# Bias rows of two expert layers: the gate or mask and the rows split into high and low parts, stacked over partitions, and multiplied in the round format instead of plain fp32

## The chip, the cores and the metric

The kernel runs on one core of a Trainium2 chip. The metric is the device time of one execution in microseconds (us). Five engines matter: TensorE (PE; its weight loads are PEld), VectorE (DVE), ScalarE (ACT), GpSimd (POOL) and SyncE (SP), which issues DMAs. Each runs its own program, and semaphores order them.

## The reference, cut to what matters

Six residual blocks follow one another on 128 tokens (2 batches of 64) of width 256: cross-attention, self-attention and a feed-forward layer with eight gated "task" experts (level 0), then cross-attention, a Mamba block with a memory, and a feed-forward layer in which each token is routed to one of eight experts (level 1). The two feed-forward layers hold the bias rows that are spoken of here:

```
# level 0: every expert counts, weighted by a gate g of one value per batch and expert
g = (relu(x @ gate_w1.T + gate_b1) @ gate_w2.T + gate_b2).mean(axis=1)
mW1 = W1 + einsum('be,efh->bfh', g, TW1);  mb1 = b1 + g @ Tb1
mW2 = W2 + einsum('be,ehf->bhf', g, TW2);  mb2 = b2 + g @ Tb2
out = gelu(x @ mW1.T + mb1) @ mW2.T + mb2
# level 1: one expert for each token
idx = argmax(x @ Wr + br)
out = gate * (gelu(x @ W1[idx] + b1[idx], exact) @ W2[idx] + b2[idx])
```

## The kernel before, in words

**Arithmetic.** The large products run in the round format (float32r in the code). An operand is written once as its high part (a cast) and once as its low part (value minus high part), and three products, high x high, high x low and low x high, are added in PSUM (`TERMS`). Small products are plain fp32; in the trace one such product stands as two weight loads and two matmuls.

**The feed-forward layers.** Expert e has a unit of 128 x 2048 for its first layer (`f1e0`.. at level 0, `m1e0`.. at level 1) and one for its second (`f2e0`.., `m2e0`..); level 0 has plain weights `f1b` and `f2b` besides. A unit is handled in two halves of 1024 columns. The high parts of the weights are made by ACT (`keep_w_hi`, line 587), the low parts by DVE (704 columns of a half, line 883) and POOL (320 columns, line 534; both for most halves), into four slots. ACT may refill a slot when PE has used the half in it, and PE waits for both low parts of a half before it multiplies it (`split_products`). In the first layer a half takes 6 products of 512 columns (line 1553), in the second 12 of 256 columns (line 1600). At level 0 the activations are scaled by the gate for each expert first: high part by ACT (line 720), low part by DVE (line 1053), an expert ahead of its weights.

**The bias.** `gtok` holds the gates of a token (8, and a one for the plain bias). PE turns it, ACT copies it to `GT` (9 rows x 128 tokens), and PE multiplies `GT` with 9 rows of `bias_rows` in plain fp32: two products of 512 columns ahead of the last expert's first layer (`layer1`, line 1545), and one of 256 columns after `f2b` (line 1608), whose end is signalled as `y_ps`. At level 1 `MASKT` (8 rows of zeros and ones) takes its place, at lines 1545 and 1860. The 9 rows of level 0 are loaded by a DMA on POOL's queue at line 550, the 8 rows of level 1 by one on SP's queue at line 507, once `y_ps` has come.

**Between the layers.** ACT applies Gelu to the two banks of hidden values (line 598, after a table load), PE turns them (line 1584), ACT writes their high part (line 601) and DVE their low part (line 890), and PE starts the second layer. After each expert's second layer DVE adds its output to `x` (lines 1065, 1067; 1265, 1268).

**POOL.** Its program is a loop over nine small powers for the norms (line 542), each of which waits for DVE. What stands in the body behind power n is done between power n and power n + 1: in n = 0 the DMAs of the context, in n = 4 the low parts of level 0's weights, in n = 5 the first four halves of level 1's (high and low), in n = 8 the other low parts.

## Time and profile before

| what | value |
|---|---|
| median of 3 runs | 496.59 us (495.06 to 496.73) |
| the profiled execution | 494.71 us, of which the span from first to last instruction is 492.9 us |
| busy in the span | PE 467.9 us (95%), DVE 267.8 (54%), ACT 238.4 (48%), POOL 109.7 (22%) |
| granted TensorE clock, mean | 0.99 |

Times of the trace count from the start of the span. A matmul's duration overlaps its neighbours', since PE works in a pipeline; what a product costs is read from the distance between two starts. "Idle before" is the time that an engine stood still ahead of an instruction, and the arrow names whose end released it. Level 0's feed-forward layer lies at 258 to 323 us of the span, level 1's cross-attention at 325 to 387, and level 1's feed-forward layer at 434 to 490.

### The profile page before, as it was taken

The page shows a single profiled execution, that of the slowest core. Times are in us where ns is not written, and L with a number is a line of the kernel's source. Part 1 is how long each engine was busy: PE and PEld are TensorE (multiplying, and loading weights), DVE is VectorE, ACT ScalarE, POOL GpSimd, SP SyncE. Part 2 cuts the span into 40 slices and gives each one's busy share as a digit, 9 for nine tenths or more (in the row PEclk, how much of TensorE's full clock was granted, in tenths as well). Part 3 has the DMA queues.
Part 4 walks back from the last instruction along what each step waited for, and adds up shares of the span by engine and source line. Part 5 has one row for each costly group of instructions (what it writes and reads, how often), then busy time and mean ns, then how long its engine had stood idle before and what let it go on. Part 6 is the DMA issues. An engine that isn't in the chain of part 4 may idle for free.

```text
span 492.9 us, 8751 instructions
## 1 busy us (share of the span) xinstructions
PE 467.9 (95%) x3642; PEld 399.5 (81%) x3642; DVE 267.8 (54%) x459; ACT 238.4 (48%) x419; POOL 109.7 (22%) x101
## 2 busy tenths in 40 slices
PE   8998999999999999999988999998999899889997
PEld 7887989898988899999765659984666798778697
DVE  2657131444255232320465989947577466469897
ACT  2576333355254241521135867814788262237772
POOL 1121000010000000000201848964000000019695
PEclk9999999999999999999999999996999999999999
DMA  8925300025000200000496999950000093164000
GB/s 286 404 96 160 162 0 1 1 75 182 1 1 0 86 1 1 1 1 1 162 424 257 300 348 418 410 246 1 2 1 1 3 396 127 76 255 173 0 1 12
DMA packets 13079, 62.53 MB, mean 127 GB/s; under 512 B 1295, under 2 KB 3727, under 8 KB 7280
## 3 DMA queue, kind: packets, MB, share of 16 engines
q1 hardware_dynamic: 11024, 54.27, 29.0%
q0 software_dynamic: 2016, 7.70, 4.4%
q8 instruction: 29, 0.48, 0.4%
q14 instruction: 10, 0.08, 0.1%
HBM read 61.84 MB, written 0.13 MB: 126 GB/s over the span
## 4 chain that ended last, share of the span: by engine, by line
PE 79%; DVE 8%; ACT 5%; POOL 3%; issue 3%; DMA 1%; SPq 0%; DVEq 0%; ACTq 0%; POOLq 0%
PE W L1406 19%; PE W L1362 15%; PE W L1553 9%; PE W L1600 7%; PE W L1640 4%; PE W L1673 4%; PE W L1379 3%; PE W L1285 2%; PE W L1690 2%; POOL w_lo L534 2%; PE W L1428 2%; POOL small L542 1%; PE W L1623 1%; PE W L1545 1%; PE W L1469 1%
## 5 line engine op out<-in xcount | busy, mean ns | idle before, releaser
L1406 PE MATMUL W<-probs_turned_hi,ctx_split_hi 128*128 128x256 f32 x256 | 72.8, 285 | 2.5 <-issue 2.5
L1406 PE MATMUL W<-probs_turned_hi,ctx_split_lo 128*128 128x256 f32 x256 | 72.4, 283 | 0.0
L1406 PE MATMUL W<-probs_turned_lo,ctx_split_hi 128*128 128x256 f32 x256 | 72.4, 283 | 0.0
L542 POOL TENSOR_TENSOR small<-small,const 128x1 f32<-128x1 f32 (+2 forms) x9 | 6.6, 730 | 241.9 <-DVE small L989 122.1
L918 DVE TENSOR_TENSOR probs_turned_lo<-W,probs_turned_hi 128x512 fp32r<-128x512 f32 x32 | 20.6, 686 | 65.2 <-ACT probs_turned_hi L645 65.2
L1406 PEld LDWEIGHTS W<-probs_turned_hi,ctx_split_hi 128*128 128x128 f32 x256 | 49.1, 192 | 3.7 <-issue 3.3
L1600 PE MATMUL W<-w_hi,acts 128*128 128x256 f32 x272 | 49.9, 285 | 1.0 <-DVE acts L890 1.0
L534 POOL TENSOR_TENSOR w_lo<-arena,w_hi 128x320 fp32r<-128x320 f32 x32 | 42.1, 1331 | 34.1 <-ACT w_hi L587 33.9
L883 DVE TENSOR_TENSOR w_lo<-arena,w_hi 128x704 fp32r<-128x704 f32 (+1 forms) x36 | 46.1, 1319 | 6.3 <-ACT w_hi L587 5.8
L1406 PEld LDWEIGHTS W<-probs_turned_lo,ctx_split_hi 128*128 128x128 f32 x256 | 49.1, 192 | 0.2
L1406 PEld LDWEIGHTS W<-probs_turned_hi,ctx_split_lo 128*128 128x128 f32 x256 | 49.1, 192 | 0.0
L664 ACT ACTIVATE pbuf<-W,small 128x1024 f32<-128x1024 f32 x16 | 17.9, 1116 | 59.5 <-DVE small L938 59.5
L534 POOL TENSOR_TENSOR w_lo<-ctxmem,w_hi 128x320 fp32r<-128x320 f32 (+1 forms) x30 | 45.9, 1546 | 2.7 <-ACT w_hi L587 2.1
L1553 PE MATMUL W<-w_hi,acts 128*128 128x512 f32 x128 | 41.9, 400 | 2.7 <-DVE acts L1053 1.4
L1600 PEld LDWEIGHTS W<-w_hi,acts 128*128 128x128 f32 x272 | 42.9, 191 | 2.0 <-issue 1.9
L587 ACT CAST w_hi<-arena 128x1024 fp32r<-128x1024 f32 x36 | 37.5, 1049 | 12.0 <-PE W L1553 6.1
L1362 PE MATMUL W<-ctx_turned_hi,q_keys_hi 128*128 128x512 f32 x128 | 41.1, 402 | 0.5 <-DVE q_keys_lo L911 0.5
L1362 PE MATMUL W<-ctx_turned_lo,q_keys_hi 128*128 128x512 f32 x128 | 39.7, 391 | 0.0
L1362 PE MATMUL W<-ctx_turned_hi,q_keys_lo 128*128 128x512 f32 x128 | 39.5, 390 | 0.0
L1285 PE MATMUL W<-const 128*128 128x128 f32 x318 | 38.9, 277 | 0.5 <-ACT xT L580 0.5
L1285 PEld LDWEIGHTS W<-const 128*128 128x128 f32 x318 | 37.3, 192 | 1.9 <-ACT xT L580 0.7
L1600 PE MATMUL W<-w_lo,acts 128*128 128x256 f32 x136 | 38.4, 283 | 0.0
(354 smaller groups left out, 871.5 us busy)
## 6 DMA issues: line engine op xcount, KB each, us to landing
arena<-units_dram SPq DMA_DIRECT2D x22, 1024.0 KB, 9.5
ctxmem<-units_dram SPq DMA_DIRECT2D x16, 1024.0 KB, 11.7
fixed<-units_dram SPq DMA_DIRECT2D x6, 1024.0 KB, 6.0
pbuf<-ctx_dram POOLq DMA_DIRECT2D x4, 512.0 KB, 6.4
ctxmem<-ctxT_dram SPq DMA_DIRECT2D x8, 256.0 KB, 11.5
ctxmem<-ctx_dram SPq DMA_DIRECT2D x2, 1024.0 KB, 14.6
scr<-ctx_dram POOLq DMA_DIRECT2D x3, 512.0 KB, 4.4
vecs<-vectors_dram POOLq DMA_DIRECT2D x1, 1040.0 KB, 7.7
```

The source lines that it names most:

```text
L534: pool.tensor_tensor(w_slot(1, p)[:, lo:hi], half_in(p)[:, lo:hi], f32(w_slot(0, p)[:, lo:hi]), ALU.subtract).then_inc(ev("lo_by_gpsimd"), 1)
L587: act.copy(w_slot(0, p), half_in(p)).then_inc(ev(hi_done(p)[0]), 1)
L664: act.activation(probs0[:, r % 2, :], W[r % 2][:, :], ACT.Exp, bias=negm[:, r:r + 1], accum_out=stat[:, r, 1:2]).then_inc(ev("exp_done"), 1)
L883: dve.tensor_tensor(w_slot(1, p)[:, lo:hi], half_in(p)[:, lo:hi], f32(w_slot(0, p)[:, lo:hi]), ALU.subtract).then_inc(ev("lo_by_vector"), 1)
L918: dve.tensor_tensor(PT[1][at], bank(4 + c).rearrange("p (t m) -> p t m", t=4), f32(PT[0][at]), ALU.subtract).then_inc(ev("pl_sb"), 1)
L1285: pe.matmul(bank(n)[:, 0:P], ident, ident, start=True, stop=True)
L1362: mm = pe.matmul(W[r % 2][:, kh * 512:(kh + 1) * 512], QP[a][:, c, j, :], CXT[z][:, c, kh * 512:(kh + 1) * 512], start=(c == 0 and n == 0) ...
L1406: mm = pe.matmul(ps, CXN[a][:, t, c * P:(c + 1) * P], PT[z][:, t, :], start=(t == 0 and n == 0), stop=(t == KEYT - 1 and n == 2))
L1553: mm = pe.matmul(bank(4 + hf), XS[a][:, e, k, :], w_slot(z, p)[:, hf * 512:(hf + 1) * 512], start=u == "m1e0" and k == 0 and n == 0, stop= ...
L1600: mm = pe.matmul(bank(n % (E + 1) % 4)[:, 0:DIM], UTS[a][:, t, :], w_slot(z, p)[:, (t % 4) * DIM:(t % 4 + 1) * DIM], start=(t == 0 and i = ...
L1640: mm = pe.matmul(W[r % 2][:, kh * 512:(kh + 1) * 512], QZ[at:at + 32, j // 2, b].rearrange("p h q -> p (h q)"), KEYS[at:at + 32, b, j // 2 ...
L1673: mm = pe.transpose(bank((4, 5, 7)[c])[:, t * P:(t + 1) * P], probs1[:, r % 4, (3 * c + t) * P:(3 * c + t + 1) * P], ident)
```

## The change

The bias products become products in the round format, one for each product of before. For that the three terms are stacked over partitions: a group of rows at partition 0, one at 32 and, at level 0, one at 64. The gate's side holds high, high, low; the rows' side holds high, low, high. Unused rows are zero. A mask of zeros and ones has no low part, so level 1 needs two groups (64 rows). Making the operands is new work:

- **POOL, in n = 0**, after the last context chunk is split: zero 96 x 1280, three DMAs of the 9 rows, a cast of 96 x 1280, and the low part of the middle group. In n = 2 and n = 7 it zeroes 128 x 96 and 128 x 64. In n = 5, behind the four halves, it casts level 1's rows (8 rows, 1024 and 256 columns, for two groups) and makes the low parts.
- **SP**: four DMAs in place of one behind `y_ps`, into `work` and `xn`.
- **DVE**, level 0: the three copies into `gtok` stay, a wait for the last and a copy of 128 x 18 are added, and, at expert 3, the low part of the turned gate (32 x 128, from PSUM). Level 1: the mask is written twice by one instruction.
- **PE and ACT**: the turned gate has 96 rows, the turned mask 64. PE waits for `gT_lo` and `rows_split` ahead of the last expert, for `rows2_split` at level 1; DVE waits for `rows2_split` before it writes `RSEL` into `work`.

```diff
@@ gpsimd
-                            pool.dma_start(bias_rows[0:E + 1, :], rows_in[0:E + 1, :]).then_inc(ev("rows_in"), 16)
...
+                    pool.wait_ge(ev("ctx_lo"), CHUNKS)
+                    pool.memset(rows_raw[0:96], 0.0).then_inc(ev("rows_zero"), 1)
+                    pool.wait_ge(ev("rows_zero"), 1)
+                    for at in BIAS_AT:
+                        pool.dma_start(rows_raw[at:at + E + 1, :], rows_in[0:E + 1, :]).then_inc(ev("rows_in"), 16)
+                    pool.wait_ge(ev("rows_in"), 16 * len(BIAS_AT))
+                    pool.tensor_copy(BR[0:96, 0:NROWS], rows_raw[0:96]).then_inc(ev("rows_hi"), 1)
+                    pool.wait_ge(ev("rows_hi"), 1)
+                    lows = BR[32:64, 0:NROWS]
+                    pool.tensor_tensor(lows, rows_raw[32:64], f32(lows), ALU.subtract).then_inc(ev("rows_split"), 1)
+                    pool.wait_ge(ev("rows_split"), 1)
...
+                    pool.wait_ge(ev("rows2_in"), 4 * 16)
+                    for n, (raw, (lo, hi)) in enumerate(((work, BIAS1), (xn, BIAS2))):
+                        for m, at in enumerate(BIAS_AT[0:2]):
+                            pool.tensor_copy(BR[at:at + E, lo:hi], raw[at:at + E, 0:hi - lo]).then_inc(ev("rows2_hi"), 1)
+                            pool.wait_ge(ev("rows2_hi"), 2 * n + m + 1)
+                        lows = BR[at:at + E, lo:hi]
+                        pool.tensor_tensor(lows, raw[at:at + E, 0:hi - lo], f32(lows), ALU.subtract)\
+                            .then_inc(ev("rows2_split"), 1)
+                        pool.wait_ge(ev("rows2_split"), n + 1)
@@ vector
-            dve.tensor_copy(gtok[:, E:E + 1], c_("ones")[:, 0:1]).then_inc(ev("gtok_ready"), 1)
+            step(dve.tensor_copy(gtok[:, E:E + 1], c_("ones")[:, 0:1]))
+            dve.tensor_copy(G3[:, 32:].rearrange("p (n e) -> p n e", n=2)[:, :, 0:E + 1], bc(gtok, 1, 2))\
+                .then_inc(ev("gtok_ready"), 1)
...
+                if e == 3:
+                    dve.wait_ge(*made("gT_sb"))
+                    dve.tensor_tensor(G3T[64:96, :], bank(3)[64:96, 0:TOK], f32(G3T[64:96, :]), ALU.subtract)\
+                        .then_inc(*tick("gT_lo"))
...
-            dve.tensor_scalar(mask, req, rsel, None, ALU.is_equal).then_inc(*tick("mask_ready"))
+            dve.wait_ge(ev("m3_zero"), 1)
+            dve.tensor_scalar(M3.rearrange("p (n e) -> p n e", n=2)[:, :, 0:E], bc(req, 1, 2), rsel, None, ALU.is_equal)\
+                .then_inc(*tick("mask_ready"))
@@ tensor
-                        pe.matmul(bank(4 + hf), biases, bias_rows[0:biases.shape[0], 512 * hf:512 * (hf + 1)],
+                        pe.matmul(bank(4 + hf), biases, BR[0:biases.shape[0], 512 * hf:512 * (hf + 1)],
...
-                layer1(f"f1e{e}", e, GT[0:E + 1, :])
+                layer1(f"f1e{e}", e, G3T[0:96, :])
...
-            pe.matmul(bank(0)[:, 0:DIM], GT[0:E + 1, :], bias_rows[0:E + 1, F:], start=False, stop=True)\
+            pe.matmul(bank(0)[:, 0:DIM], G3T[0:96, :], BR[0:96, F:NROWS], start=False, stop=True)\
...
-                layer1(f"m1e{e}", e, MASKT[0:E, :])
+                layer1(f"m1e{e}", e, G3T[0:64, :])
...
-            pe.matmul(bank(0)[:, 0:DIM], MASKT[0:E, :], bias_rows[0:E, F:], start=True, stop=True)\
+            pe.matmul(bank(0)[:, 0:DIM], G3T[0:64, :], BR[0:64, F:NROWS], start=True, stop=True)\
```

## Rows read from the trace of the kernel before

**Rows 1.** The page, its part 4: the chain that ended last, by engine.
```profile
PE 79%; DVE 8%; ACT 5%; POOL 3%; issue 3%; DMA 1%; SPq 0%; DVEq 0%; ACTq 0%; POOLq 0%
```

**Rows 2.** Busy time by stage: stretch, length, each engine's busy us (instructions), clock, DMA.
```profile
280.00:288.00 8.00, 7.31 (x30) 5.16 (x30) 8.00 (x11) 5.73 (x7) 5.57 (x5) 1.00 1.09 269
293.30:295.50 2.20, 1.36 (x9) 0.92 (x9) 0.89 (x2) 2.02 (x4) 0.00 (x0) 1.00 1.00 417
299.20:310.00 10.80, 10.80 (x90) 10.80 (x91) 10.65 (x12) 7.81 (x8) 9.20 (x9) 1.00 1.03 419
466.60:480.00 13.40, 13.40 (x112) 13.40 (x113) 13.23 (x15) 10.23 (x11) 12.51 (x9) 1.00 0.01 1
336.30:346.40 10.10, 9.90 (x46) 5.77 (x48) 5.31 (x10) 6.11 (x17) 2.30 (x1) 0.50 0.00 0
```

**Rows 3.** Tile bias_rows: count, ns minimum/median/maximum, first and last start, form.
```profile
L1545 PE MATMUL W<-bias_rows,pbuf x8: 587/587/692, 288.4 to 460.9; 9*128 9x512 f32 x4, 8*128 8x512 f32 x4
L1608 PE MATMUL W<-bias_rows,pbuf x2: 374/426/478, 298.5 to 298.8; 9*128 9x256 f32 x2
```

**Rows 4.** Timeline of PE, last expert, first layer, level 0: start, duration, form, count.
```profile
288.04 0.39 PE L1553 MATMUL W<-w_hi,acts 128*128 128x512 f32 x1
288.36 1.98 PE L1545 MATMUL W<-bias_rows,pbuf 9*128 9x512 f32 x4
...
290.60 0.39 PE L1553 MATMUL W<-w_lo,acts 128*128 128x512 f32 x1
290.83 0.63 PE L1553 MATMUL W<-w_hi,acts 128*128 128x512 f32 x2
...
292.90 0.39 PE L1553 MATMUL W<-w_hi,acts 128*128 128x512 f32 x1
```

**Rows 5.** Timeline of DVE in the same layer; a bracket holds the idle time before.
```profile
265.84 1.79 DVE L1053 SCALAR_TENSOR_TENSOR acts<-xT,small,acts 128x128 fp32r<-128x128 f32 x6
...
271.66 1.85 DVE L1053 SCALAR_TENSOR_TENSOR acts<-xT,small,acts 128x128 fp32r<-128x128 f32 x2
...
287.81 2.35 DVE L883 TENSOR_TENSOR w_lo<-arena,w_hi 128x704 fp32r<-128x704 f32 x2
```

**Rows 6.** Groups of DVE by form: shapes, count, busy us, mean ns, idle before.
```profile
L925 DVE COPY scr<-W 128x128 f32<-128x128 f32 x8 | 2.2, 275 | 14.3 <-PE W L1428 14.3
```

**Rows 7.** Timeline of PE around the bias of level 0's second layer.
```profile
298.27 0.28 PE L1600 MATMUL W<-w_hi,acts 128*128 128x256 f32 x1
298.48 0.69 PE L1608 MATMUL W<-bias_rows,pbuf 9*128 9x256 f32 x2
...
299.33 0.28 PE L1600 MATMUL W<-w_lo,acts 128*128 128x256 f32 x1
```

**Rows 8.** Timeline of PE at level 1, around the bias products of both layers.
```profile
459.17 0.40 PE L1553 MATMUL W<-w_hi,acts 128*128 128x512 f32 x1
...
461.75 0.39 PE L1553 MATMUL W<-w_lo,acts 128*128 128x512 f32 x1
...
466.60 0.36 PE L1600 MATMUL W<-w_hi,acts 128*128 128x256 f32 x1 [0.19 <-DVE acts L890]
```

**Rows 9.** Timeline of DVE: both low parts of level 1's last expert.
```profile
457.77 3.03 DVE L883 TENSOR_TENSOR w_lo<-ctxmem,w_hi 128x704 fp32r<-128x704 f32 x2
```

**Rows 10.** Timeline of ACT ahead of level 1's Gelu.
```profile
460.73 1.28 ACT L598 ACT_TABLE_LOAD   x1
463.79 0.60 ACT L598 ACTIVATE work<-W 128x512 f32<-128x512 f32 x1 [1.78 <-PE W L1553]
```

**Rows 11.** Timeline of POOL: its power n = 1.
```profile
236.26 0.56 POOL L542 TENSOR_TENSOR small<-small,const 128x1 f32<-128x1 f32 x1 [122.10 <-DVE small L989]
```

**Rows 12.** Groups of POOL by form, columns as in rows 6.
```profile
L534 POOL TENSOR_TENSOR w_lo<-ctxmem,w_hi 128x1024 fp32r<-128x1024 f32 x4 | 9.5, 2363 | 0.3
```

**Rows 13.** Timeline of DVE in the first attention.
```profile
165.80 0.68 DVE L911 TENSOR_TENSOR q_keys_lo<-fixed,q_keys_hi 128x512 fp32r<-128x512 f32 x1
169.89 1.22 DVE L930 TENSOR_REDUCE small<-W 128x1 f32<-128x1024 f32 x1 [3.41 <-PE W L1362]
```

More of the change, by code:

```diff
@@ L145 @@
 BIAS1, BIAS2 = (0, F), (F, F + DIM)
+BIAS_AT = (0, 32, 64)
 NROWS = F + DIM
@@ L299, in perceiver_kernel @@
         vecs = sb("vecs", NVECS)
-        bias_rows = sb("bias_rows", NROWS)
+        BR = stack.enter_context(nc.sbuf_tensor("bias_rows", [P, NROWS + P], F32R))
         x = sb("x", DIM)
@@ L356, in perceiver_kernel @@
         lmax, zsum, zrec = (cut(small, 297 + n, 1) for n in range(3))
-        rl, req, mask = (cut(small, 176 + 8 * n, E) for n in range(3))
+        rl, req = (cut(small, 176 + 8 * n, E) for n in range(2))
         rmax, rsel, rneg, rz, gate = (cut(small, 304 + n, 1) for n in range(5))
@@ L382, in perceiver_kernel @@
         U = cut(work, 0, F)
-        HG, HM, GT = cut(pbuf, 0, KT, TOK), cut(pbuf, 256, KT, B * E), cut(pbuf, 304, TOK)
-        MASKT = cut(pbuf, 0, TOK)
+        HG, HM = cut(pbuf, 0, KT, TOK), cut(pbuf, 256, KT, B * E)
+        G3T = BR[:, NROWS:]
+        rows_raw = cut(pbuf, 2048, NROWS)
+        G3, M3 = cut(pbuf, 1024, 96), cut(pbuf, 1024, 64)
+        gtok, mask = G3[:, 0:E + 1], M3[:, 0:E]
         def w_slot(part, p):
@@ L506, in _ @@
                     sync.wait_ge(ev("y_ps"), 1)
-                    sync.dma_start(bias_rows[0:E, :], rows_in[E + 1:2 * E + 1, :]).then_inc(ev("rows2_in"), 16)
+                    for at in BIAS_AT[0:2]:
+                        for raw, (lo, hi) in ((work, BIAS1), (xn, BIAS2)):
+                            sync.dma_start(raw[at:at + E, 0:hi - lo], rows_in[E + 1:2 * E + 1, lo:hi])\
+                                .then_inc(ev("rows2_in"), 16)
             sync.wait_ge(ev("y_used"), 2 * (E + 1))
@@ L549, in _ @@
                             pool.dma_start(vecs[:, :], vecs_in.partition_broadcast(P)).then_inc(ev("vecs_in"), 16)
-                            pool.dma_start(bias_rows[0:E + 1, :], rows_in[0:E + 1, :]).then_inc(ev("rows_in"), 16)
                             pool.dma_start(gatew, gate_in).then_inc(ev("gatew_in"), 16)
+                    pool.wait_ge(ev("ctx_lo"), CHUNKS)
[9 more added lines that the diff above has]
+                    pool.wait_ge(ev("rows_split"), 1)
+                if n == 2:
+                    pool.memset(G3, 0.0).then_inc(ev("g3_zero"), 1)
+                if n == 7:
+                    pool.memset(M3, 0.0).then_inc(ev("m3_zero"), 1)
                 if n == 1:
@@ L725, in _ @@
                     act.wait_ge(ev("gT_ps"), 1)
-                    act.copy(GT[0:E + 1, :], bank(3)[0:E + 1, 0:TOK]).then_inc(*tick("gT_sb"))
+                    act.copy(G3T[0:96, :], bank(3)[0:96, 0:TOK]).then_inc(*tick("gT_sb"))
             keep_w_hi("f2b")
@@ L826, in _ @@
             act.wait_ge(*made("maskT_ps"))
-            act.copy(MASKT[0:E, :], bank(0)[0:E, 0:TOK]).then_inc(*tick("maskT_sb"))
+            act.copy(G3T[0:64, :], bank(0)[0:64, 0:TOK]).then_inc(*tick("maskT_sb"))
             for n, (hf, k) in enumerate(QUARTERS):
@@ L1045, in _ @@
             dve.wait_ge(ev("gmix_ready"), 1)
-            dve.tensor_copy(gtok[0:NQ, 0:E], gmix[0:NQ, 0, :]).then_inc(ev("gtok_ready"), 1)
-            dve.tensor_copy(gtok[NQ:P, 0:E], gmix[NQ:P, 1, :]).then_inc(ev("gtok_ready"), 1)
-            dve.tensor_copy(gtok[:, E:E + 1], c_("ones")[:, 0:1]).then_inc(ev("gtok_ready"), 1)
+            dve.wait_ge(ev("g3_zero"), 1)
+            dve.tensor_copy(gtok[0:NQ, 0:E], gmix[0:NQ, 0, :])
+            dve.tensor_copy(gtok[NQ:P, 0:E], gmix[NQ:P, 1, :])
+            step(dve.tensor_copy(gtok[:, E:E + 1], c_("ones")[:, 0:1]))
+            dve.tensor_copy(G3[:, 32:].rearrange("p (n e) -> p n e", n=2)[:, :, 0:E + 1], bc(gtok, 1, 2))\
+                .then_inc(ev("gtok_ready"), 1)
             for e in range(E):
@@ L1115, in _ @@
                     step(dve.reciprocal(rinv1, z1s))
+                    dve.wait_ge(ev("rows2_split"), 2)
                     dve.tensor_tensor(RSEL, bc(rinv1, 2, 32), bc(c_("ownhead"), 1, ROWT), ALU.mult)\
@@ L1573, in _ @@
                     pe.wait_ge(*made("gT_sb"))
-                    pe.wait_ge(ev("rows_in"), 16)
-                layer1(f"f1e{e}", e, GT[0:E + 1, :])
+                    pe.wait_ge(*made("gT_lo"))
+                    pe.wait_ge(ev("rows_split"), 1)
+                layer1(f"f1e{e}", e, G3T[0:96, :])
                 if e == 0:
-                    pe.wait_ge(ev("gtok_ready"), 3)
-                    pe.transpose(bank(3)[0:E + 1, 0:P], gtok, ident).then_inc(ev("gT_ps"), 1)
+                    pe.wait_ge(ev("gtok_ready"), 1)
+                    pe.transpose(bank(3)[0:96, 0:P], G3, ident).then_inc(ev("gT_ps"), 1)
             def turn_hidden(n):
@@ L1839, in _ @@
             pe.wait_ge(*made("mask_ready"))
-            pe.transpose(bank(0)[0:E, 0:P], mask, ident).then_inc(*tick("maskT_ps"))
+            pe.transpose(bank(0)[0:64, 0:P], M3, ident).then_inc(*tick("maskT_ps"))
             pe.wait_ge(*made("hn_lo"))
@@ L1856, in _ @@
                 if e == E - 1:
-                    pe.wait_ge(ev("rows2_in"), 16)
-                layer1(f"m1e{e}", e, MASKT[0:E, :])
+                    pe.wait_ge(ev("rows2_split"), 2)
+                layer1(f"m1e{e}", e, G3T[0:64, :])
             turn_hidden(1)
-            pe.matmul(bank(0)[:, 0:DIM], MASKT[0:E, :], bias_rows[0:E, F:], start=True, stop=True)\
+            pe.matmul(bank(0)[:, 0:DIM], G3T[0:64, :], BR[0:64, F:NROWS], start=True, stop=True)\
                 .then_inc(ev("y_ps"), 1)
```

3 lines of the change are left out of this document (1 added, 2 removed).

## The prediction, made before the changed kernel was run

> **What bounds the kernel now.** I read the chain that ended last first: PE holds 79% of it, and no other engine more than 8% [rows 1]. So a PE product that is shortened can pay, if PE does not then wait for somebody else. The busy time by stage tells where that holds [rows 2]. In both second layers PE has no gap (10.80 of 10.80 us at 299 to 310, 13.40 of 13.40 at 466 to 480): PE sets the pace, at 10.80 / 90 = 0.12 us a product. In level 0's first layer it is DVE that has no gap (8.00 of 8.00 us at 280 to 288, PE 7.31): there the low parts set the pace. The tile view then gives the bias products themselves: 4 fp32 products of 512 columns as 8 matmul records (median 587 ns) and, at line 1608, one of 256 as 2 records [rows 3]; the last one, at line 1860, has the same form. As records overlap, I price them by distances between starts.
>
> **Level 0, first layer.** A round-format product of 512 columns follows its neighbour by 0.23 us (290.60 to 290.83). The last one ahead of the bias starts at 288.04, so its turn ends at 288.27; the second one behind starts at 290.60, so the first one's turn began at 290.37 [rows 4]. The two fp32 products thus hold PE for 2.10 us. As two round products they should hold it for 2 x 0.23 = 0.46: the number of columns is the same, and I take the number of rows to matter no more for 96 than it does for 128. That frees 1.64 us of PE. But behind the bias PE needs the last expert's low parts, and DVE finishes the two halves at 287.81 + 2.35 = 290.16 [rows 5]. Today PE comes at 290.37 and finds both; then it would come at 288.73, and the second half's 6 products (1.38 us) can't start before 290.16, give or take 0.1 for the signal. They would end at 291.64, where they now end at 292.90 + 0.23 = 293.13: 1.5 us gained, less what the change adds to DVE's own stream.
>
> It adds two things there. The first is the copy of 18 columns and the wait ahead of the first scaled activations: those start at 265.84 [rows 5], PE waits for them, ACT for PE's slots and DVE for ACT, so the delay reaches the whole layer. The second is the low part of the turned gate at expert 3. Neither operation is in the trace. The nearest row is a copy of 128 columns from PSUM, 0.275 us [rows 6]; on the other side, an operation of 128 columns with both inputs in SBUF takes 1.85 / 2 = 0.92 us while POOL works, against 1.79 / 6 = 0.30 while it doesn't [rows 5]. I take 0.20 for the copy and 0.25 for the subtraction, which has only one input in SBUF and so is nearest to the copy from PSUM: 0.45 together, between 0.3 and 1.2. **Gain 1.05 us, between 0.3 and 1.2.** It passes on, since Gelu, the turns and the second layer are one chain behind this layer's end.
>
> **Level 0, second layer.** The last product ahead starts at 298.27 and holds PE to 298.39; the second behind starts at 299.33, so the turn of the first began at 299.21: 0.82 us for the fp32 product [rows 7], against 0.12 for a round one. **Gain 0.70 us**, since PE sets the pace there. DVE is close behind (10.65 of 10.80 us busy [rows 2]), but its stream starts with the output whose `y_ps` is signalled by this very product, so it moves along; were DVE to hold its place, all of it would be lost.
>
> **Level 1, first layer.** The same reckoning gives 459.40 to 461.52, 2.12 us [rows 8], against 0.46: 1.66 us. Here DVE adds nothing, and it has both low parts by 457.77 + 3.03 = 460.80 [rows 9]; PE would want the second half's at 459.40 + 0.46 + 1.38 = 461.24. Next late is ACT: its table load ends at 462.01, and Gelu would start at 463.79 - 1.66 = 462.13 [rows 10]. The cover is 0.12 us, which is why I don't count on more. **Gain 1.66 us**, between 1.4 and 1.7.
>
> **Level 1, second layer.** The product at line 1860 lies in the wait for the hidden values' low part: PE still idles 0.19 us behind it, for DVE [rows 8]. Shortening it only lengthens that wait: nothing. The mask's instruction has 8 more columns on the way to the masked activations; I put 0.05 us on it.
>
> **What is added elsewhere.** POOL's first block waits for the last context chunk, with which its work of today ends; after that it idles 122.10 us until 236.26 [rows 11]. By the subtraction of 1024 columns (2.36 us [rows 12]), 1280 columns cost 2.95, and the whole block some 15 us with its DMAs: hidden, eight times over. Only the powers are queued behind its waits, and the next is asked for at 236. The two zeroings cost a fraction of a microsecond behind powers whose successors are many microseconds off. The second block (two casts and a subtraction, twice) starts when the four halves are done: in the stretch 336.3 to 346.4 POOL has one instruction left, of 2.30 us [rows 2], and DVE asks for the block's end only before `RSEL`, after the last of 16 rounds. SP's four DMAs come behind `y_ps` as the one did; the weights of level 0 are all issued ahead of them. Without that cover, three more issues would cost about a microsecond in front of level 1's units.
>
> One rule of the Trainium skill speaks against this work on POOL. The row first: DVE's 0.30 us became 0.92 beside POOL [rows 5]. The page "SBUF — State Buffer", section "Who interferes with whom", says that a VectorE instruction with two SBUF inputs shares a port with GpSimd instructions that read SBUF, and that whichever comes second waits for the whole instruction. The rows agree. By that rule the first block can hold up DVE in the first attention, which the sum leaves out; that is rival 4.
>
> **The sum.** 1.05 + 0.70 + 1.66 - 0.05 = 3.36 us. From the profiled execution's 494.71 that is 491.35; that execution lies 1.88 below the median of the runs, so from 496.59 I predict 493.2 us, 0.68% less.
>
> **Rivals.**
> 1. *DVE keeps level 0.* If its stream doesn't move (a blocked subtraction of 0.92 us, and a second layer in which it becomes the bound), both gains there are lost: 1.6 us remain, 495.0. For it: 8.00 of 8.00 and 10.65 of 10.80 us busy. Against it: the second layer's stream waits for `y_ps` today.
> 2. *The stacked product is no shorter.* Then DVE's 0.45 us and the mask stay as a loss: 497.1. Against it: products of 128 rows already go at 0.23 us.
> 3. *The clock, slower than before.* The wait at 466 grows from 0.19 to some 0.75 us, as the product that fills it shrinks. At 336.3 to 346.4 the granted clock was 0.50, its lower level of 1.2 GHz, for 10.10 us behind an idle stretch of PE [rows 2]. Were the longer wait enough to bring that about at 465, ten microseconds of work on PE's pace would take some 5 us more: 498.3. It decides at the point where the wait drops the clock. Against it: level 0's like stretch (293.3 to 295.5, PE busy 1.36 of 2.20) had the clock at 1.00, and keeps it today [rows 2].
> 4. *POOL's first block holds up DVE in the first attention.* One instruction that reads SBUF, of 2.95 us, delays one low part of the query keys. At most that much comes on top: 496.2. Against it: that low part ends at 166.5 and DVE then idles 3.41 us [rows 13].
>
> **How the numbers follow.** The forecast has 0.69, rival 1 0.17, rival 2 0.04, rival 3 0.05, rival 4 0.05. A change of 0.5% is 2.48 us, about what a measurement of this kernel can tell: 494.1 is the bound. The forecast's own bounds (gain 2.4 to 3.5) reach from 493.1 to 494.2, and runs of before spread over 1.7 us, so about a tenth of it ends above 494.1. Faster 0.61, same 0.34, slower 0.05 (rival 3 with a weak gain, or the costs of two rivals together). The range goes from 491.6 to 495.4: it takes in rival 1 and leaves out rivals 2 to 4 and the forecast's tails, under 0.2 together.
>
> **What would show it.** Right: at lines 1545 and 1608 one record for each product, starts 0.23 and 0.12 us apart; level 0's last first-layer product follows DVE's last low part; at 466 a longer wait; PE without gaps in both second layers. Wrong: bias products that still hold PE for about 1 us each, DVE idle nowhere in the second layer while PE waits, a granted clock under 1.00 in a new place, or PE waiting for `rows_split` or `rows2_split`.

## The result, and the profile after

| | before | changed |
|---|---|---|
| median (range) of 20 runs, us | 495.16 (494.37 to 497.02) | 494.5 (488.95 to 497.47) |
| profiled execution, us (span) | 494.71 (492.9) | 496.38 (494.6) |
| mean granted clock, profiled execution | 0.99 | 0.979 |

The ratio is 0.9965, 95% interval 0.995 to 0.9981: 1.7 us less, between 0.9 and 2.5. The ratio leaves out two runs of the changed kernel that count as slow (496.38 us, the profiled one, and 497.47, both at a mean clock of 0.979); over all twenty the medians differ by 0.66 us and the means by 1.25. The forecast was 3.36 us less. The time lies in the forecast's range, but within the 0.5% that had been given only 0.34; half of the forecast gain or more is missing.

The page of the changed kernel first: its span, the granted clock in 40 slices, and its chain by engine, which answers [rows 1].

```profile
span 494.6 us, 8763 instructions
...
PEclk8999999999999999999999999995799999999999
...
PE 76%; DVE 8%; POOL 6%; ACT 5%; issue 3%; DMA 1%; SPq 0%; DVEq 0%; ACTq 0%; POOLq 0%
```

POOL has gone from 3% to 6% of the chain, and two slices (334 to 359 us) have a clock of 0.5 and 0.7. Next the tile view of the bias rows (form as in [rows 3]).

```profile
L1589 PE MATMUL W<-bias_rows x4: 392/395/494, 290.5 to 462.8; 96*128 96x512 f32 x2, 64*128 64x512 f32 x2
...
L1653 PE MATMUL W<-bias_rows x1: 283/283/283, 299.2 to 299.2; 96*128 96x256 f32 x1
```

Eight and two records have become four and one. The timeline of PE answers [rows 4], [rows 7] and [rows 8]; it begins with expert 0 of level 0. Two products of the kernel before stand ahead of it, to compare with: expert 0's first one and the query product of level 1's cross-attention.

```profile
266.51 0.50 PE L1553 MATMUL W<-w_hi,acts 128*128 128x512 f32 x1 [1.38 <-DVE acts L1053]
...
325.95 3.84 PE L1623 MATMUL W<-xT,scr 128*128 128x128 f32 x32 [0.46 <-ACT xT L580]
```

```profile
268.76 0.50 PE L1597 MATMUL W<-w_hi,acts 128*128 128x512 f32 x1 [1.54 <-DVE acts L1089]
...
290.28 0.40 PE L1597 MATMUL W<-w_hi,acts 128*128 128x512 f32 x1
290.51 0.63 PE L1589 MATMUL W<-bias_rows 96*128 96x512 f32 x2
290.98 0.48 PE L1597 MATMUL W<-w_hi,acts 128*128 128x512 f32 x1
291.30 0.39 PE L1597 MATMUL W<-w_lo,acts 128*128 128x512 f32 x1
...
292.23 0.73 PE L1597 MATMUL W<-w_hi,acts 128*128 128x512 f32 x2
...
293.72 0.40 PE L1597 MATMUL W<-w_hi,acts 128*128 128x512 f32 x1
...
299.21 0.28 PE L1653 MATMUL W<-bias_rows 96*128 96x256 f32 x1
299.33 0.28 PE L1645 MATMUL W<-w_hi,acts 128*128 128x256 f32 x1
...
321.11 0.45 PE L1645 MATMUL W<-w_hi,acts 128*128 128x256 f32 x2
...
326.41 3.84 PE L1668 MATMUL W<-xT,scr 128*128 128x128 f32 x32 [0.46 <-ACT xT L613]
...
337.01 2.08 PE L1685 MATMUL W<-ctxmem,scr 32*128 32x512 f32 x4 [2.15 <-ACT pbuf L798]
...
462.16 0.40 PE L1597 MATMUL W<-w_hi,acts 128*128 128x512 f32 x1
462.49 0.73 PE L1589 MATMUL W<-bias_rows 64*128 64x512 f32 x2
463.14 0.50 PE L1597 MATMUL W<-w_hi,acts 128*128 128x512 f32 x1
...
468.29 0.35 PE L1645 MATMUL W<-w_hi,acts 128*128 128x256 f32 x1 [0.50 <-DVE acts L923]
```

At level 0 the two stacked products hold PE from 290.51 to 290.98, 0.47 us. Read as the forecast read the kernel before, up to 0.23 us ahead of the second product behind them (291.30), it is 0.56 (2.10 before). The third holds it from 299.21 to 299.33, 0.12 (0.82 before). At level 1 the two take longer than forecast (0.86 us, worked out below).

The timeline of DVE (as in [rows 5]) has the two added operations, and the low parts of which the first two are the last expert's:

```profile
268.01 0.18 DVE L1083 COPY pbuf<-pbuf 128x18 f32<-128x18 f32 x1
...
278.08 0.29 DVE L1096 TENSOR_TENSOR bias_rows<-W,bias_rows 32x128 fp32r<-32x128 f32 x1
...
290.04 4.65 DVE L916 TENSOR_TENSOR w_lo<-arena,w_hi 128x704 fp32r<-128x704 f32 x4
```

The timeline of POOL has the first added block, and then level 0's second layer, where it never stands still:

```profile
153.72 1.16 POOL L559 MEMSET pbuf<- 96x1280 f32 x1 [37.55 <-DVE ctx_split_lo L934]
...
160.13 2.95 POOL L567 TENSOR_TENSOR bias_rows<-pbuf,bias_rows 32x1280 fp32r<-32x1280 f32 x1
238.33 0.57 POOL L548 TENSOR_TENSOR small<-small,const 128x1 f32<-128x1 f32 x1 [75.25 <-DVE small L1022]
...
297.11 9.03 POOL L540 TENSOR_TENSOR w_lo<-arena,w_hi 128x320 fp32r<-128x320 f32 x6 [3.97 <-ACT w_hi L620]
306.10 9.00 POOL L540 TENSOR_TENSOR w_lo<-ctxmem,w_hi 128x320 fp32r<-128x320 f32 x6
315.06 6.00 POOL L540 TENSOR_TENSOR w_lo<-arena,w_hi 128x320 fp32r<-128x320 f32 x4
```

Last the busy time by stage, columns as in [rows 2]; the last row is the execution's start.

```profile
335.20:352.20 17.00, 15.19 (x75) 8.76 (x75) 8.87 (x15) 9.63 (x23) 9.60 (x9) 0.50 0.01 2
...
8.00:10.00 2.00, 2.00 (x11) 2.00 (x11) 0.23 (x1) 1.04 (x1) 0.00 (x0) 0.50 1.00 301
```

**Where the time went, by this trace.** I take the start of the same product in both traces. At expert 0 of level 0 the changed kernel is 2.25 us late: 2.09 from the start, where this execution had a stretch at half clock that the one before had not, and 0.16 from PE's longer wait (1.54 us, 1.38 before). At the end of that layer it is 0.82 late (293.72 + 0.23 against 293.13). So the layer gained 2.09 - 0.82 = 1.27 us. Behind the next bias product 0.12 is left (0.70 gained), but at the query product of level 1's cross-attention it is 0.46 again (326.41 against 325.95): 0.34 given back. Behind the cross-attention it is 3.0. It is 3.03 where level 1's masked products end, and 1.69 at 468.29 (466.60 before [rows 8]): 1.34 gained at level 1. In all 1.27 + 0.36 + 1.34 = 2.97 us gained, against the forecast's 3.36. Against that stand 2.09 us lost at the start and 2.5 in the cross-attention. In both places the trace shows the same instructions at half clock for longer: at the start 3.4 us (none on record before), in the cross-attention 17.1 us (10.2 before). The stretch at the start needs no cause in the change: an execution of the kernel before with idle products, at the end of the experiments, has it too.

So there were two questions. Are the 2.97 us there when the clock is held? And does the change itself cause the stretches at half clock, or did this one execution have bad luck?

### The profile page after: what moved, and what is told of

It is laid out like the page before. It is cut to its first block, busy times and chain, and to the rows that moved or that the text cites. A ratio compares the mean times of both kernels' runs of the same rounds, so it can differ in the third digit from the quotient of the medians.

```text
span 494.6 us, 8763 instructions
## 1 busy us (share of the span) xinstructions
PE 468.6 (95%) x3636; PEld 401.7 (81%) x3636; DVE 267.7 (54%) x461; ACT 238.4 (48%) x419; POOL 124.6 (25%) x114
## 4 chain that ended last, share of the span: by engine, by line
PE 76%; DVE 8%; POOL 6%; ACT 5%; issue 3%; DMA 1%; SPq 0%; DVEq 0%; ACTq 0%; POOLq 0%
PE W L1450 19%; PE W L1406 14%; PE W L1597 9%; POOL w_lo L540 5%; PE W L1645 5%; PE W L1685 4%; PE W L1718 4%; PE W L1423 3%; PE W L1735 2%; PE W L1329 2%; PE W L1472 2%; DMA fixed<-units_dram 1%; POOL small L548 1%; PE W L1358 1%; PE W L1668 1%
## 5 line engine op out<-in xcount | busy, mean ns | idle before, releaser
L540 POOL TENSOR_TENSOR w_lo<-arena,w_hi 128x320 fp32r<-128x320 f32 x32 | 43.7, 1383 | 30.6 <-ACT w_hi L620 30.4
```

Of the source, the lines that this page charges most:

```text
L540: pool.tensor_tensor(w_slot(1, p)[:, lo:hi], half_in(p)[:, lo:hi], f32(w_slot(0, p)[:, lo:hi]), ALU.subtract).then_inc(ev("lo_by_gpsimd"), 1)
```

## Experiments

How the mean clock is read: the stretch of 10.2 us at half clock in a span of 493 lowers the mean by 10.2 / 2 / 493 = 0.010. A run at 0.99 thus had some 10 us at half clock, one at 0.986 some 14, one at 0.983 some 17, and one at 0.979 some 21; at 1.00 next to none is on record. In the 68 runs of the kernel before that stood beside the experiments the mean was 0.99 in 51, 0.989 in 5, 0.986 in 8. In the 20 of the changed kernel it was 0.986 in 14, 0.979 in 3, 0.983, 0.99 and 0.996 in one each. So 18 of 20 are at 0.986 or less, against 11 of 68. That is not chance: something in the change adds some 3.4 us at half clock, or more, to nearly every run.

The mean does not hold all of it. Here are the same 3 us near the start in two of the executions below (both places filled, the changed kernel first; columns as in [rows 2]):

```profile
9.00:12.00 3.00, 3.00 (x38) 2.88 (x38) 1.92 (x2) 0.93 (x2) 0.76 (x1) 1.00 1.01 394
9.00:12.00 3.00, 3.00 (x22) 3.00 (x21) 1.23 (x1) 0.92 (x2) 0.74 (x1) 1.00 1.00 384
```

PE is busy throughout in both and the clock is given as 1.00 in both, but the second one gets through 22 products for 38; by 10.7 us it is 1.81 us behind. So two executions at the same mean clock can still lie that far apart, and I compare medians of several runs, or traces from a product behind the start on.

In the expectations A says that the savings are whole and the clock hides them, B that they are lost on the way, and F that the clock falls by chance. C is POOL's second block as the cause of the longer stretch, D (D') the place in time of the cross-attention, and E the longer wait ahead of expert 0. "Idle products" are products of 128 columns whose result nobody reads.

**Clock held in the cross-attention.** Nine idle products fill the wait of 2.15 us in it, in the kernel before and in the changed one:

```diff
+            pe.wait_ge(ev("self_sb"), 1)
+            for _ in range(9):
+                pe.matmul(bank(6)[:, 3 * P:4 * P], ident, ident, start=True, stop=True)
```

> The kernel before, with 9 products of 128 x 128 in plain fp32 (0.24 us each in the trace) put into PE's idle stretch of 2.15 us ahead of the third score product of level 1's cross-attention. Their result goes into a bank that nobody reads and changes nothing. If that idle stretch is what lowers the granted clock, the clock stays at 1.00 from 336 to 347 us and the kernel gains what the slow rounds cost: in the profile of before three rounds take 4.1, 5.5 and about 3.5 us where later ones take 2.97, so about 3 to 5 us less than before (490 to 493 us). If the stretch is not the cause, the time is that of before and the clock still falls to 0.50.

> The changed kernel with the same 9 products at the same place. Theory A (the savings at the bias products are whole, and the slow stretch of the clock hides them): with the clock at 1.00 in both, this kernel lies 2.7 to 3.4 us under the kernel before with the same fill. Theory B (the savings are mostly lost on the way, the clock is by the way): it lies 0.5 to 1.5 us under it. Its spans should also scatter less than the 488.95 to 497.47 us of the changed kernel.

Before with the fill: 491.42 us (ratio 0.9926, 0.9905 to 0.9947), clock 1.00 in five runs of six. Changed with the fill: 490.17 (0.9895, 0.9871 to 0.9919), clock 1.00 in two runs (487.79 and 487.97 us) and 0.997 in four (489.42 to 491.04). At 1.00 the profiled spans are 488.9 and 486.0: 2.9 us, as the trace had it, though that is two runs of one kernel against five of the other; the medians of all six differ by 1.25 us, which by itself is what theory B expected. The 0.997 of the changed kernel is a stretch of about 3.4 us at half clock; the profile, of a run at 1.00, can't place it. It comes in four runs of six here, and in one of six of the kernel before with the same fill.

**POOL's second block left out.** Level 1's bias rows are then not made, and PE and DVE wait for the DMAs in place of `rows2_split`:

```diff
-                    pool.wait_ge(ev("rows2_in"), 4 * 16)
-                    for n, (raw, (lo, hi)) in enumerate(((work, BIAS1), (xn, BIAS2))):
...
-                        pool.wait_ge(ev("rows2_split"), n + 1)
```

> The changed kernel without POOL's second block: the high and low parts of level 1's bias rows are not made (so level 1 multiplies its mask with the rows of level 0), and POOL rests from 339 us as it does in the kernel before. Theory C (POOL's work beside the slow rounds makes the slow stretch longer): the mean clock rises from 0.986 to 0.990 in most runs and the time falls by 1 to 2 us against the changed kernel, to 492.5 to 493.5. Theory A (the length of the slow stretch does not hang on POOL): the same time as the changed kernel, about 494, and the same clocks.

494.48 us (ratio 0.9972, 0.9953 to 0.9992), as the changed kernel; the clock is 0.986 in ten runs of twelve, 0.99 in two (491.65 and 491.61 us). POOL's block is not what costs. But the profile shows where the extra 3.4 us at half clock can lie. PE's timeline at expert 0, and the windows behind it (columns as in [rows 2]):

```profile
268.15 0.50 PE L1588 MATMUL W<-w_hi,acts 128*128 128x512 f32 x1 [1.54 <-DVE acts L1080]
```

```profile
268.00:270.00 2.00, 1.85 (x6) 1.52 (x7) 1.15 (x5) 0.72 (x3) 0.00 (x0) 0.74 0.98 397
270.00:272.00 2.00, 2.00 (x7) 1.51 (x6) 0.40 (x1) 1.04 (x1) 0.35 (x1) 0.50 1.00 410
272.00:274.00 2.00, 2.00 (x10) 1.59 (x9) 0.56 (x2) 1.15 (x3) 1.25 (x2) 0.91 0.99 418
```

Behind the wait of 1.54 us the clock falls to 0.50 and is back at 272.3. From expert 0's first product to the layer's last one it takes 26.49 us; in the changed kernel's profile, which has the same wait but kept its clock there, 24.96. The fall costs 1.53 us.

**Place in time.** The changed kernel with 7 more idle products between the levels, which move the cross-attention later:

```diff
-            stay_warm(5, 11)
+            stay_warm(5, 18)
```

> The changed kernel with 7 more products of 128 x 128 (1.67 us) in the turn between level 0's feed-forward layer and level 1's cross-attention, so that this attention begins about where it does in the kernel before. Theory D (the slow stretch is longer in the changed kernel because the attention begins 1.6 us earlier against something that has a fixed place in time): the clocks return to those of before and the time stays at about that of the changed kernel or falls, although 1.6 us of work is added. Otherwise (the place of the stretch is free in each execution): the same clocks as the changed kernel, and 1.2 to 1.7 us more, about 495.7.

495.44 us (1.0014, 0.9994 to 1.0034), clock 0.986 in six runs, 0.983 in three, 0.979 in three. No run came back to 0.99, and the median is 0.9 us above the changed kernel's: by its own expectation this speaks against theory D. I left D open all the same, since the wait of 1.54 us at expert 0 was still there, and a fall of the clock at expert 0 moves what comes behind it, too.

**The wait taken back.** The copy of 18 columns goes behind expert 0's two scaled activations, which then wait for nothing new:

```diff
-            step(dve.tensor_copy(gtok[:, E:E + 1], c_("ones")[:, 0:1]))
-            dve.tensor_copy(G3[:, 32:].rearrange("p (n e) -> p n e", n=2)[:, :, 0:E + 1], bc(gtok, 1, 2))\
-                .then_inc(ev("gtok_ready"), 1)
+            dve.tensor_copy(gtok[:, E:E + 1], c_("ones")[:, 0:1])
...
+                if e == 0:
+                    dve.wait_ge(ev("xl_ready"), B)
+                    dve.tensor_copy(G3[:, 32:].rearrange("p (n e) -> p n e", n=2)[:, :, 0:E + 1], bc(gtok, 1, 2))\
+                        .then_inc(ev("gtok_ready"), 1)
```

> The changed kernel with one instruction moved: VectorE's new copy of 128 x 18 stands behind the scaled activations of expert 0 and no longer ahead of them. Theory E (the copy lengthens PE's wait ahead of expert 0 from 1.38 to 1.54 us, and with that the granted clock falls there for 3.4 us in most executions, as the profile without POOL's second block shows at 268.9 to 272.3): PE's wait goes back to about 1.38 us, the mean clock of most runs from 0.986 to 0.990, and the time falls by some 2 us, to 492 to 492.8. Theory F (that fall of the clock comes by chance or from somewhere else): the same clocks as the changed kernel and no more than 0.2 us less.

493.89 us (0.9961, 0.9935 to 0.9986). PE's wait is back at 1.38 us:

```profile
268.21 0.50 PE L1599 MATMUL W<-w_hi,acts 128*128 128x512 f32 x1 [1.38 <-DVE acts L1087]
```

The clock is 0.99 in four runs (491.09 to 493.05 us), 0.986 in three (492.73 to 494.21) and 0.983 in five (494.56 to 496.17); the profile, of the last sort, has no fall at expert 0 and 17.1 us at half clock in the cross-attention. That is less than theory E expected (0.99 in most runs, 492 to 492.8 us). So the copy accounts for part of the loss at most, and the place in time was still open.

**The wait alone, in the kernel before.** A wait and a copy of 18 columns into unused space, where the change has them, and nothing else:

```diff
             dve.tensor_copy(gtok[:, E:E + 1], c_("ones")[:, 0:1]).then_inc(ev("gtok_ready"), 1)
+            dve.wait_ge(ev("gtok_ready"), 3)
+            dve.tensor_copy(cut(pbuf, 1024, 2, E + 1), cut(const, 0, 2, E + 1)).then_inc(ev("spare"), 1)
```

> The kernel before with VectorE's wait and its copy of 128 x 18 alone (into a place that nobody reads), ahead of the scaled activations of expert 0; the bias stays in plain fp32. Theory E: PE's wait there grows to about 1.54 us, the mean clock falls to 0.986 in most runs, and the time rises by 1.5 to 2.5 us, to 496.5 to 497.5. Theory F: the clock stays at 0.990 and the time rises by 0.1 to 0.3 us.

498.01 us, ratio 1.0047 (1.0023 to 1.0071): 0.20 us of DVE's time cost 2.3 us (1.1 to 3.5). The mean clock is 0.979 in four runs of ten, 0.982 in one, 0.986 in three, 0.99 in two, where the kernel before has 0.99. PE's wait, and the stretch behind it:

```profile
268.12 0.50 PE L1555 MATMUL W<-w_hi,acts 128*128 128x512 f32 x1 [1.58 <-DVE acts L1055]
```

```profile
270.00:272.00 2.00, 2.00 (x7) 1.52 (x6) 0.39 (x1) 1.04 (x1) 0.34 (x1) 0.50 1.01 406
```

Expert 0's first product to the layer's last one takes 27.95 us, 26.39 in the kernel before: 1.56 for the fall, as above. And the cross-attention has 17.1 us at half clock here, though nothing was changed in it. The loss is larger than theory E had it (498.01 us against 496.5 to 497.5).

A fall does not follow each time. Of the five profiles with a wait of 1.54 or 1.58 us at expert 0, two have it (this one and the one without POOL's second block), and three have not (the changed kernel, that kernel with nine idle products, and with the shift above); of the five with 1.38 none has it. The closest pair is this profile and one of a run below, the kernel before with seven more idle products. In both PE's first products go at half pace until 9.5 us, and expert 0 comes at nearly the same time:

```profile
267.98 0.50 PE L1553 MATMUL W<-w_hi,acts 128*128 128x512 f32 x1 [1.38 <-DVE acts L1053]
```

There the clock is 1.00 from 268 to 274 us. The waits differ by 0.20 us, and one of the two keeps its clock.

**Both places filled.** The nine idle products, and six more ahead of expert 0:

```diff
             mm.then_inc(*tick("g_ps"))
+            stay_warm(6, 6)
             for e in range(E):
```

> The changed kernel with 9 products in the idle stretch of level 1's cross-attention and 6 more (1.4 us) in PE's wait ahead of expert 0 of level 0. If these are the two places at which the clock falls, it stays at 1.00 in nearly all runs, and the time is 487.5 to 489 us in all of them. If the fall ahead of expert 0 has another cause, some runs still show 0.997 and 2 to 3 us more.

> The kernel before with the same two fills: what the change gains when the clock is out of it. Clock 1.00; 490.5 to 491.5 us. The savings at the bias products (1.3, 0.4 and 1.3 us by the profiles) put the changed kernel 2.7 to 3.2 us under this one; if they are lost on the way, 1.5 us or less.

Changed: 490.12 us (0.9889, 0.9866 to 0.9911), clock 0.996 or 0.997: the profile shows one stretch of 3.4 us at half clock left, now ahead of the filled wait, at 332.6. So the clock did not stay at 1.00 in any run, as it had been expected to. Before: 492.17 (0.9929, 0.9907 to 0.995), clock 1.00 in all six. Their difference of 2.05 us is no clean measure of the change: the changed kernel's clock wasn't held, and the other one's profile has its first products at half pace until 10.6 us, which its clock does not show (the two rows above).

**Place in time again, without the wait.** 7 more idle products between the levels, now in the kernel with the late copy, and in the kernel before; the edit is that of `stay_warm(5, 18)` above.

> The changed kernel with its 128 x 18 copy moved behind expert 0's activations (as in the run e5_g3_late) and with 7 more idle products of 128 columns on PE between the two levels, which move level 1's cross-attention about 1.7 us later against the clock. Theory D' (the cross-attention's stretch at half clock is 10 or 17 us long by where it falls in time): the shift takes it back to 10 us, the mean granted clock is 0.99 in nearly all executions, and the time is 492 to 493 us in spite of the added 1.7. If the place in time doesn't matter: clocks of 0.983 to 0.99 in turn as in e5, and about 1.7 us more than its 493.9, so 495.5.

> The kernel before with the same 7 more idle products between the two levels. Theory D': its cross-attention comes later against the clock by 1.7 us, from -0.3 us (cold start less restart) to -2.0, which is where the changed kernel had 17 us at half clock; so mean clocks of 0.983 to 0.986 in many executions and 497 to 499 us. If the place in time doesn't matter: clock 0.99 as before and at most 1.7 us more, 495.2 to 496.9.

With the late copy: 493.4 us (0.9979, 0.9951 to 1.0008), clock 0.99 in eight runs of twelve (four of twelve without the shift), seven of them within 492.79 to 493.41. In the kernel before: 498.2 (1.0047, 1.0024 to 1.007), clock 0.982 or 0.983 in six of twelve, 0.986 in two, 0.989 or 0.99 in four. In the kernel before that is what theory D' expected, against 17 of 25 runs at 0.99 without the shift beside it. With the late copy D' had expected 0.99 in nearly all runs, and eight of twelve against four of twelve could be chance. In the profiles one and the same edit goes with a clock that stays up longer in one kernel and less long in the other. The timelines of PE, first with the late copy and the shift, then the kernel before with the shift: the first score products behind the wait of 2.15 us, and the third ones.

```profile
337.88 1.42 PE L1687 MATMUL W<-ctxmem,scr 32*128 32x512 f32 x4 [2.15 <-ACT pbuf L798]
...
346.23 1.13 PE L1687 MATMUL W<-ctxmem,scr 32*128 32x512 f32 x4
```

```profile
339.10 2.07 PE L1640 MATMUL W<-ctxmem,scr 32*128 32x512 f32 x4 [2.15 <-ACT pbuf L765]
...
348.75 2.08 PE L1640 MATMUL W<-ctxmem,scr 32*128 32x512 f32 x4
```

In the first the clock falls only behind the restart, and the third ones go at full speed (1.13 us). In the second they are still at half (2.08). Set out over the profiles without a fill, and one with it, with the stage's length from its first score product to PE's turn of `xn`, the input of the block behind it (us):

| kernel | clock falls at | PE restarts at | fall less restart | half clock for | stage |
|---|---|---|---|---|---|
| late copy, shifted | 338.58 | 337.88 | +0.70 | 6.8 | 61.1 |
| before | 336.16 | 336.50 | -0.34 | 10.2 | 62.5 |
| changed, no second block | 337.21 | 337.87 | -0.66 | 10.2 | 62.4 |
| changed | 335.19 | 337.01 | -1.82 | 17.1 | 65.0 |
| before, shifted | 337.21 | 339.10 | -1.89 | 17.1 | 65.0 |
| late copy | 334.27 | 336.42 | -2.15 | 17.1 | 64.9 |
| changed, shifted | 335.84 | 338.33 | -2.49 | 17.1 | 64.7 |
| before with the wait | 337.16 | 339.67 | -2.51 | 17.1 | 64.7 |
| before, filled | no fall | | | 0 | 58.6 |

The earlier the clock falls ahead of the restart, the longer it stays down. PE's work in the stage is the same in all rows but the last. A shift of a microsecond or two against the clock, whatever it comes from, goes with 10.2 or 17.1 us, that is with 2.5 us of time. Each row is one execution. The Trainium skill, page "TensorE: Matmul & The Clock Gate", section "What's actually happening", says that what watches TensorE's activity runs freely and does not begin anew with a kernel. The table agrees with it, and so do the runs of one kernel that differ in their mean clock; why exactly -0.66 and -1.82 part ways no run here shows.

**Both with the clock held, nearly.** The late copy, and idle products in three waits: 5 ahead of expert 0, and 2, 3 and 5 around the self products of the cross-attention's two batches; the same in the kernel before.

```diff
+            stay_warm(6, 5)
...
+                if b == 0:
+                    stay_warm(2, 2)
+                else:
+                    pe.wait_ge(ev("self_sb"), 1)
+                    for _ in range(3):
+                        pe.matmul(bank(6)[:, 3 * P:4 * P], ident, ident, start=True, stop=True)
...
+            for _ in range(5):
+                pe.matmul(bank(6)[:, 3 * P:4 * P], ident, ident, start=True, stop=True)
```

> The changed kernel with the late copy and idle products in PE's three longest waits around the cross-attentions (5 ahead of level 0's expert 0; 2, 3 and 5 around the two batches' self products of level 1's cross-attention). If the rest of the forecast gain went into the clock, the clock is 1.00 in nearly all executions and the time 487.5 to 488.5 us, below the fills of e2 (490.2) and e6 (490.1), and below both kernels. If the clock was not where it went, about 490 as those.

> The kernel before with the same idle products as e11. Clock 1.00 in nearly all executions, 490.7 to 491.5 us. What e11 is faster by than this one is the change without the clock: 2.9 to 3.2 us by the sum of the steps in the traces (1.27 + 0.36 + 1.34, with the late copy 0.1 more); a difference under 2 us would say that part of the forecast saving isn't there even with the clock held.

488.75 us with the change, ratio 0.9871 (0.9836 to 0.9905): the best of all, better than either kernel. 491.87 without it, 0.9924 (0.9894 to 0.9953). The clock is 0.999 or 1.00 in four runs of six and in six of eight, and 0.997 in the others; nearly all at 1.00 had been expected of both. The medians differ by 3.12 us, those of the runs at 0.999 or 1.00 by 2.86, the lowest runs by 2.67. PE's timelines, changed kernel first: expert 0, the query product of the cross-attention, and the start of level 1's second layer.

```profile
266.85 0.50 PE L1599 MATMUL W<-w_hi,acts 128*128 128x512 f32 x1 [0.17 <-DVE acts L1087]
...
324.50 3.84 PE L1671 MATMUL W<-xT,scr 128*128 128x128 f32 x32 [0.46 <-ACT xT L613]
...
460.48 0.35 PE L1648 MATMUL W<-w_hi,acts 128*128 128x256 f32 x1 [0.50 <-DVE acts L923]
```

```profile
268.91 0.50 PE L1553 MATMUL W<-w_hi,acts 128*128 128x512 f32 x1 [0.17 <-DVE acts L1053]
...
328.35 3.84 PE L1624 MATMUL W<-xT,scr 128*128 128x128 f32 x32 [0.46 <-ACT xT L580]
...
465.53 0.35 PE L1601 MATMUL W<-w_hi,acts 128*128 128x256 f32 x1 [0.19 <-DVE acts L890]
```

The distances between the two are 2.06, 3.85 and 5.05 us. The first is from the start (3.4 us at half clock, at 7.7 to 11.1 us, in the second kernel's execution alone). So level 0 gained 1.79 from expert 0's first product on, as in the first traces (2.25 - 0.46), and level 1 1.20, where those had 1.34. It makes 2.99 in all, with the clock held; the first traces' 2.97 had lost 0.16 of it to the wait ahead of expert 0.

## Why the prediction was right in its sum and short in the time

**The bias products: right at level 0.** The stacked ones go at the pace of 128 rows: 0.47 us for two of 512 columns, where the forecast had 0.46 (0.56 by its own way of reading), and 0.12 for one of 256. Rival 2 falls.

**Level 0, first layer: right, 1.27 us for 1.05.** DVE is the limit at its end, as forecast. PE's two products at 292.23 span 0.73 us where an undelayed pair spans 0.63, so PE waits some 0.1 for the last low part. The copy took 0.18 us (0.20 forecast) and the subtraction 0.29 (0.25). Of the copy 0.16 reached PE. Of the subtraction nothing reached the layer's end: DVE's last low parts start 2.23 us later than before (290.04 against 287.81 [rows 5]), when expert 0 was already 2.25 late. That is where the layer gained more than forecast.

**Level 0, second layer: 0.36 for 0.70, a small form of rival 1, with the wrong engine.** The forecast looked at DVE, which it took to move along. What came late is POOL. Its 16 low parts run from 297.11 to 321.06 without a pause, 1.50 us a half, and PE's last half starts at 321.11, where the last of them ends (DVE's last one had ended by 320.3); PE's own pace is 12 x 0.12 = 1.44. In the trace before POOL had 9.20 us of 10.80 busy [rows 2]: that looked like room, but the idle parts were waits for ACT, which waited for slots from PE. How long POOL takes beside DVE stood further on in the timeline of POOL in the kernel before, where it no longer waits, and there it is 1.50 us a half as well:

```profile
313.55 6.00 POOL L534 TENSOR_TENSOR w_lo<-arena,w_hi 128x320 fp32r<-128x320 f32 x4
```

**Level 1, first layer: 1.34 for 1.66 (1.20 in the last pair).** The mis-sized term is the bias itself. Its two products hold PE from 462.16 + 0.23 = 462.39 to the turn of the next one. The product after that one starts at 463.48, so that turn began at 463.25: 0.86 us for the forecast's 0.46. The weight loads (PEld) show a pause of 0.36 us twice, ahead of 462.49 and of 463.14, in which PE waited for nothing that the profile shows; at level 0, with the same lines, there is none. The kernel before has such a pause ahead of its bias rows at both levels. Its loads first, then those of the changed kernel:

```profile
288.36 0.29 PEld L1545 LDWEIGHTS W<-bias_rows,pbuf 9*128 9x128 f32 x2 [0.35 <-issue]
...
459.50 0.29 PEld L1545 LDWEIGHTS W<-bias_rows,pbuf 8*128 8x128 f32 x2 [0.36 <-issue]
```

```profile
462.49 0.29 PEld L1589 LDWEIGHTS W<-bias_rows 64*128 64x128 f32 x2 [0.36 <-issue]
463.14 0.19 PEld L1597 LDWEIGHTS W<-w_hi,acts 128*128 128x128 f32 x1 [0.36 <-issue]
```

It goes with the number of rows. In the changed kernel's trace every load of 64 or 32 rows right behind one of 128 has a pause (0.12 to 0.43 us where the profile names no engine), and the two loads of 96 rows behind one of 128 have 0.04 and none. So the forecast's "no more for 96 than it does for 128" held for level 0's 96 rows and was carried over to level 1's 64, where it doesn't. What makes the pause stays open, and no run here gave level 1 the 96 rows of level 0; by the two measured costs I would estimate 0.86 - 0.56 = 0.3 us from that.

The cover of ACT that the forecast feared to be thin held: the table load ended at 464.99, Gelu started at 465.49 for PE.

**Level 1, second layer: right.** The shorter product lies in a longer wait (0.50 us for 0.19, where rival 3 had some 0.75), and the clock there stays at 1.00. The mask's wider instruction cost nothing that can be seen, 0.05 forecast.

**POOL's blocks: right, by a wide margin.** The first took from 153.72 to 163.08, 9.4 us (15 forecast), and the next power came after 75.25 us of idle time. The forecast let it start where POOL's work of before ends, some 122 us ahead of that power; it waited for DVE's last low part of the context instead. Rival 4 falls: from 11 us to expert 0 PE's lateness against the kernel before stays between 1.99 and 2.09 us, so the attention between them lost nothing to speak of. The second was hidden too: without it the time is the same (494.48 us).

**The clock: the step that failed.** Rival 3 had the right mechanism and the wrong places. It asked whether the wait at 466 would drop the clock, and gave 0.05. The forecast let the copy of 18 columns cost 0.20 us "ahead of the first scaled activations", named PE's wait there, and did not ask what 1.54 us of waiting do to the clock, where 1.38 did nothing in any of five profiles. And it took the 10.10 us at half clock in the cross-attention [rows 2] for a property of that stage, when they go with the moment at which the stage begins. The run of the kernel before with the wait alone shows the first, worth 1.5 us a time, and the shifted run of the kernel before shows the second, worth 2.5. Taken together: 2.97 us gained, about 1.5 given back in the typical run at 0.986, and 1.45 remain, where 0.7 (medians) to 1.7 (the ratio) were measured. In which of the places (the start, expert 0, the cross-attention) a given run of the changed kernel at 0.986 had its extra 3.4 us isn't known; only profiled executions show it, and the one of the changed kernel had its own at the start and in the cross-attention. What the runs do show is that with the waits filled the gain is back.

**Luck.** The time lies in the forecast's range because that range reaches up to 495.4, to take in rival 1, and that did not come in its size. And 493.2 was counted from 496.59 us, the median of three runs; that of twenty is 495.16, from which the same forecast gives 491.8, and 494.5 came.

## What to carry to other kernels

Price an addition ahead of a wait of TensorE not only by its length, but by what the longer wait does to the granted clock: 0.2 us on VectorE cost 2.3 (1.1 to 3.5). Before you judge a change of less than one per cent, compare the mean clock of the runs and the pace of the first products, which that mean can miss, and time both kernels again with the long waits filled by idle products: here that told 3 us of saving from 1.5 us of clock. Look at the number of rows of a product's weights, too, and not only at its columns. And an engine that is 85% busy beside another may have no room at all, if its idle time is only that of waiting for the engine that you make faster.

## What the runs showed of the hardware

- A wait of 1.54 or 1.58 us was followed by 3.4 us at half clock in two profiles of five, at a price of 1.53 and 1.56 us; a wait of 1.38 us in the same place in none of five.
- A wait of 2.15 us (1.93 and 1.95 in two profiles) went with 6.8, 10.2 or 17.1 us at half clock, by the place of the fall in time, with the same work behind it.
- Nine idle products of 128 columns in that wait keep the clock at 1.00 in five runs of six and shorten the stage from 62.5 to 58.6 us; the kernel before became 3.7 us faster by that alone.
- The clock on record was 1.00 from 9 to 12 us in two executions of which one got through 38 products and the other through 22.
- A load of 64 or fewer rows behind one of 128 rows starts after a pause (0.35 and 0.36 us at the bias rows of 8, 9 and 64 rows behind products of 512 columns); one of 96 rows does not (0.04 us and none). Two products of 512 columns held PE for 0.86 us with 64 rows and for 0.56 with 96.
- VectorE's and GpSimd's low parts of one half (704 and 320 columns), side by side, take 1.50 us on either engine (VectorE's with its addition of the output in between), and neither has a pause.
